# Stages behind the attention slots of a two-layer block: f16 pairs, token-major results, interleaved chunks

### Which function is being tuned?

```python
# x: (2, 1024, 128) float32; 16 heads of 64; hidden width 512; all float32
def attn_a(x):      # causal, 16 heads
    q, k, v = (einsum('bse,hed->bhsd', x, W) + b for W, b in ((Wq, bq), (Wk, bk), (Wv, bv)))
    s = where(causal, q @ k.T / sqrt(64), -inf)
    out = softmax(s) @ v                     # heads side by side: (2, 1024, 1024)
    return out @ Wo + bo
def attn_b(x):      # one head of 128, causal, with a linear bias
    s = (x @ W_qk) @ x.T / sqrt(128) + (kpos - qpos) * alibi_slope
    return softmax(where(causal, s, -inf)) @ (x @ W_v.T)
def ffn(x):
    return relu(x @ w1 + b1) @ w2 + b2
x = x + attn_a(layernorm(x))
x = x + ffn(layernorm(x))
x = x + attn_b(layernorm(x))
x = x + ffn(layernorm(x))                    # same w1, b1, w2, b2
```

### What was edited?

All operands behind the slots become f16 pairs. The weights are scaled by powers of two: their squares are summed on ScalarE in the slot before the last, and gains and inverse gains are made from them on TensorE, VectorE and GpSimd. Wo, w1 and w2 are loaded behind the last projections of the slots (Wo for the second time), and split there rather than at the start. The projections that end a stage take the activations as the stationary operand and the weights as the moving one, 128 tokens at a time, so that the result is token-major and is scaled and added to x straight from PSUM; the bias rows are added to x by GpSimd. The normalisation of the late stages moves from VectorE to ScalarE (xn = rstd * x + shift, with the shift made by GpSimd), h_lo from VectorE to GpSimd, and the second attention's outputs are added to x in one instruction instead of two. The calls of each engine are written out as a list in which chunks of neighbouring stages, and the last slot, are interleaved.

```diff
--- before.py
+++ after.py
-    QB_BANKS, V2_BANKS, OB_BANKS = (0, 5), (1, 4), ((7, 1), (3, 5))
-    MAX_B_AT = (((), (), ()), ((), (0,), (1,)), ((2,), (3,), (4,)), ((5, 6, 7), (), ()))
-    MAX_B_NEXT = ((0,), (1,), (2,), (3,), (4,), (5,), (6, 7), (), ())
-    OB_FIRST = (0, 1)
-    OB_AT = [tuple(r for r in (2 * n + 2, 2 * n + 3) if r < NU) for n in range(FW * CHUNKS + 2)]
-    NORM_STEP = 6
+    LB, QVB = 2, 7
+    TR_BANKS, H_BANKS, H_RING = (3, 4, 7), (5, 6), 8
+    Y_BANKS = ((0, 1), (0, 1), (0, 3))
+    S_BANKS, OB_BANKS = ((5, 6), (3, 4)), ((1, 0), (1, 7))
+    K_ORDER = ((0, 0), (0, 1), (0, 2), (1, 0), (1, 1), (0, 3), (1, 2), (1, 3), (2, 0), (2, 1), (2, 2), (2, 3))
+    k_of = {stage_chunk: n for n, stage_chunk in enumerate(K_ORDER)}
+    LN_ORDER = tuple((0, c) for c in range(4)) + ((1, 0), (1, 1), (1, 2), (2, 0), (2, 1), (1, 3), (2, 2), (2, 3), (3, 0), (3, 1), (3, 2), (3, 3))
+    ln_of = {stage_chunk: n for n, stage_chunk in enumerate(LN_ORDER)}
...
-    wo_hi = sb("wo_hi", [P, OB, E], F32R)
-    wo_lo = sb("wo_lo", [P, OB, E], F32R)
-    w1_hi = sb("w1_hi", [P, F], F32R)
-    w1_lo = sb("w1_lo", [P, F], F32R)
-    w2_hi = sb("w2_hi", [P, FW, E], F32R)
-    w2_lo = sb("w2_lo", [P, FW, E], F32R)
+    wo_hi = sb("wo_hi", [P, OB, E], F16)
+    wo_lo = sb("wo_lo", [P, OB, E], F16)
+    w1_hi = sb("w1_hi", [P, F], F16)
+    w1_lo = sb("w1_lo", [P, F], F16)
+    w2_hi = sb("w2_hi", [P, FW, E], F16)
+    w2_lo = sb("w2_lo", [P, FW, E], F16)
...
+    h32 = sb("h32", [P, H32_RING, BANK], F32)
+    h_hi = sb("h_hi", [P, H_RING, BANK], F16)
+    h_lo = sb("h_lo", [P, H_RING, BANK], F16)
+    qb_hi = sb("qb_hi", [P, T], F16)
+    qb_lo = sb("qb_lo", [P, T], F16)
...
                     store_pair(u // 2 - 1)
-                if u == HEADS - 2:
-
-                    sp.wait_ge(piece_lo, 4 * PAIRS)
+                if u == HEADS - 4:
+
                     for n in range(2):
                         sp.wait_ge(scratch_out[n], 16 * (PP // 2))
                     load_outputs(0)
+                if u == HEADS - 3:
+
+                    sp.wait_ge(piece_lo, 4 * PAIRS)
+                    sp.wait_ge(v_lo_done, VUNITS)
+                    for n in range(2):
+                        sp.wait_ge(k_moved[n], 48 * PAIRS)
+                        sp.wait_ge(q_moved[n], 48 * PAIRS)
+                    sp.dma_start(wo_raw[:, :, :], Wo.rearrange("(k p) e -> p k e", p=P)).then_inc(late_in, 16)
+                    sp.dma_start(w1_raw[:, :], w1).then_inc(late_in, 16)
+                    sp.dma_start(w2_raw[:, :, :], w2.rearrange("(m p) e -> p m e", p=P)).then_inc(late_in, 16)
+                    load_outputs(1)
...
+            for u in range(HEADS - 1):
                 pe_slot(u)
-            for step in range(NU):
-                outputs(HEADS - 1, step)
-
-
-            def turn_result(n):
-
-                pe.wait_ge(yT_ready, n + 1)
-                if n >= 1:
...
+            def turn_block(c, blk):
+
+                n = OB * c + blk
+                if blk == 0:
+                    pe.wait_ge(o_back[c % 2], 16 * (c // 2 + 1))
+                if n == 2:
+                    pe.wait_ge(row_made, 2)
+                    pe.wait_ge(tail_normed, 2)
+                if n >= 3:
+                    pe.wait_ge(ot_lo_done, n - 2)
+                for j in range(CT):
+                    last = nc.tensor.transpose(bank(TR_BANKS[n % 3])[:, P * j:P * (j + 1)], o_in[c % 2][:, blk, j, :], ident[:, :])
+                last.then_inc(ot_full, 1)
+
...
+            def output_tile(c, j):
+
+                if j == 0:
+                    pe.wait_ge(ot_lo_done, OB * (c + 1))
+                    pe.wait_ge(wts_lo_done, 1)
+                result_free(k_of[0, c], j)
+                rows, cols = slice(P * j, P * (j + 1)), slice(P * (j % 2), P * (j % 2) + P)
+                for blk in range(OB):
+                    last = three(bank(Y_BANKS[0][j // 2])[:, cols], oT_hi[:, c % 2, blk, rows], oT_lo[:, c % 2, blk, rows], wo_hi[:, blk, :], wo_lo[:, blk, :],
+                                 start=(blk == 0), stop=(blk == OB - 1))
+                last.then_inc(y_full, 1)
...
+            def hidden(y, m):
+
+                layer, c, n = y // CHUNKS, y % CHUNKS, FW * y + m
+                if m == 0:
+                    pe.wait_ge(xt_lo_done, ln_of[1 + 2 * layer, c] + 1)
+                if n == 0:
                     pe.wait_ge(o_ready, NG * HEADS)
+                    pe.wait_ge(wts_lo_done, 3)
+                if n >= 2:
+                    pe.wait_ge(h_hi_done, n - 1)
+                if y == CHUNKS and m < 2:
+                    pe.wait_ge(s32_done, NU)
+                blk, cols = slice(P * m, P * (m + 1)), slice(BANK * c, BANK * (c + 1))
+                three(bank(H_BANKS[n % 2]), w1_hi[:, blk], w1_lo[:, blk], xT_hi[:, cols], xT_lo[:, cols]).then_inc(h_full, 1)
+
+            def forward(y, j):
+
+                if j == 0:
+                    pe.wait_ge(h_lo_done[y // CHUNKS], FW * (y % CHUNKS + 1))
+                result_free(k_of[1 + y // CHUNKS, y % CHUNKS], j)
+                if y == CHUNKS and j == 0:
+                    pe.wait_ge(ob_read, QT)
+                if y == CHUNKS and j == 2:
+                    pe.wait_ge(s32_done, NU * B)
+                rows, cols = slice(P * j, P * (j + 1)), slice(P * (j % 2), P * (j % 2) + P)
+                for m in range(FW):
+                    r = (FW * y + m) % H_RING
+                    last = three(bank(Y_BANKS[1 + y // CHUNKS][j // 2])[:, cols], h_hi[:, r, rows], h_lo[:, r, rows], w2_hi[:, m, :], w2_lo[:, m, :],
+                                 start=(m == 0), stop=(m == FW - 1))
+                last.then_inc(y_full, 1)
+
+            def queries_b(c):
...
+            turn_block(0, 0)
+            turn_block(0, 1)
+            turn_block(0, 2)
+            outputs(HEADS - 1, 0)
+            outputs(HEADS - 1, 1)
+            turn_block(0, 3)
+            turn_block(0, 4)
+            turn_block(0, 5)
+            outputs(HEADS - 1, 2)
+            turn_block(0, 6)
+            outputs(HEADS - 1, 3)
+            outputs(HEADS - 1, 4)
+            outputs(HEADS - 1, 5)
+            turn_block(0, 7)
+            turn_block(1, 0)
+            outputs(HEADS - 1, 6)
+            turn_block(1, 1)
+            outputs(HEADS - 1, 7)
+            outputs(HEADS - 1, 8)
+            output_tile(0, 0)
+            turn_block(1, 2)
+            turn_block(1, 3)
+            turn_block(1, 4)
+            output_tile(0, 1)
...
+            hidden(7, 2)
+            hidden(7, 3)
+            forward(6, 0)
+            forward(6, 1)
+            forward(6, 2)
+            forward(6, 3)
+            forward(7, 0)
+            forward(7, 1)
+            forward(7, 2)
+            forward(7, 3)
...
+            def tail_squares():
+
+                act.wait_ge(small_in, 80)
+                act.wait_ge(late_in, 48)
+                for n, raw in enumerate((wo_raw, w1_raw, w2_raw, wqk_raw, wv2_raw, b1_sb)):
+                    if n:
+                        act.wait_ge(tail_sq, n)
+                    raw = raw[:]
+                    if len(raw.shape) == 3:
+                        junk = tail_junk[:, 0:raw.shape[1], :]
+                    else:
+                        junk = tail_junk[:, :, :].rearrange("p k e -> p (k e)")[:, 0:raw.shape[1]]
+                    nc.scalar.activation(junk, raw, ACT.Square, accum_out=tail_sums[:, n:n + 1]).then_inc(tail_sq, 1)
+
+            def tail_high(n):
+
+                if n == 0:
+                    act.wait_ge(tail_ready, 1)
+                    act.wait_ge(row_made, 1)
+                hi, raw = ((wo_hi, wo_raw), (w1_hi, w1_raw), (w2_hi, w2_raw), (wqk_hi, wqk_raw), (wv2_hi, wv2_t))[n]
+                nc.scalar.mul(hi[:], raw[:], tail_gains[:, n:n + 1]).then_inc(wts_hi_done, 1)
+
...
+            for u in range(HEADS - 2):
                 act_slot(u)
-
-
-            def result_high(n, bias, scale=1.0):
-
-                if n >= 2:
...
+            def hidden_high(y, m):
+
+                n = FW * y + m
+                act.wait_ge(h_full, n + 1)
+                if n >= H32_RING:
+                    act.wait_ge(h_lo_done[(n - H32_RING) // (FW * CHUNKS)], (n - H32_RING) % (FW * CHUNKS) + 1)
+                if m == 0 and y >= 2:
+                    act.wait_ge(y_full, CT * (k_of[1 + (y - 2) // CHUNKS, (y - 2) % CHUNKS] + 1))
+                src = bank(H_BANKS[n % 2])
+                nc.scalar.activation(h32[:, n % H32_RING, :], src, ACT.Relu, bias=b1_g[:, m:m + 1]).then_inc(h32_done, 1)
+                nc.scalar.activation(h_hi[:, n % H_RING, :], src, ACT.Relu, bias=b1_g[:, m:m + 1]).then_inc(h_hi_done, 1)
...
-                nc.scalar.activation(yT[:, n % 2, :], bank(2 + n % 2), ACT.Identity, bias=bias, scale=scale).then_inc(yT_ready, 1)
...
+            late_norm(ln_of[1, 0])
+            chunk_high(ln_of[1, 0])
+            block_high(2, 0)
+            block_high(2, 1)
+            block_high(2, 2)
+            hidden_high(0, 0)
...
```

(426 more changed lines are left out.)

866 lines of the change are left out of this document (427 added, 439 removed).

### What did one profiled run look like?

How to read it: one execution, slowest core, us unless ns; L and a number is a source line. 1 busy time by engine, 2 the same in 40 slices (tenths; PEclk the granted TensorE clock), 3 DMA queues, 4 the chain that set the end, 5 groups by cost and what they waited for, 6 DMA issues and landing times.

```text
span 596.6 us, 16752 instructions
## 1 busy us (share of the span) xinstructions
PE 550.6 (92%) x6314; PEld 392.8 (66%) x6314; DVE 468.8 (79%) x1440; ACT 458.6 (77%) x877; POOL 400.9 (67%) x382
## 2 busy tenths in 40 slices
PE   4788999899999999999999999989799998789796
PEld 3454666566666766676667667656688776657674
DVE  4578888788888888888888888873378798688674
ACT  3668889889899989998998999889355883264485
POOL 5669899778888888888888888889500231066310
PEclk9989999999999999999999999999899997799799
DMA  8622323233342432333333424304571000000001
GB/s 194 159 54 66 88 82 106 55 90 91 91 107 59 113 98 74 106 92 90 91 84 92 112 55 116 88 31 169 194 240 44 1 1 0 1 1 1 2 19 53
DMA packets 35328, 47.89 MB, mean 80 GB/s; under 512 B 10776, under 2 KB 16688, under 8 KB 35248
## 3 DMA queue, kind: packets, MB, share of 16 engines
q1 hardware_dynamic: 33136, 46.29, 28.7%
q10 hardware_dynamic: 2112, 0.54, 0.5%
HBM read 12.21 MB, written 9.44 MB: 36 GB/s over the span
## 4 chain that ended last, share of the span: by engine, by line
PE 68%; DVE 12%; issue 9%; ACT 8%; POOL 2%; DMA 1%; SPq 0%; DVEq 0%; ACTq 0%; POOLq 0%
PE psum L531 9%; PE psum L587 8%; PE psum L588 8%; PE psum L485 7%; PE psum L487 6%; PE psum L486 6%; PE psum L569 5%; PE psum L567 5%; PE psum L568 5%; PE psum L743 2%; PE psum L590 2%; ACT p L1007 2%; DMA w_raw<-in_L_attn_a_Wk 1%; DVE st_lo L1144 1%; ACT p_hl L1008 1%
## 5 line engine op out<-in xcount | busy, mean ns | idle before, releaser
L1577 POOL TENSOR_TENSOR p_hl<-p,p_hl 128x512 f16<-128x512 f32 x288 | 326.2, 1158 | 46.9 <-ACT p_hl L1008 43.4
L1161 DVE CUSTOM_DVE_ANT_0 max_junk<-psum,mask_s 128x1024 bf16<-128x1024 f32 (+7 forms) x256 | 190.2, 753 | 32.6 <-issue 32.4
L1007 ACT ACTIVATE p<-psum 128x512 f32<-128x512 f32 x288 | 177.0, 615 | 17.1 <-PE psum L590 14.1
L1008 ACT ACTIVATE p_hl<-psum 128x512 f16<-128x512 f32 x288 | 178.1, 618 | 0.0
L567 PE MATMUL psum<-v_all,p_hl 128*128 128x65 f16 x1152 | 125.9, 194 | 2.8 <-POOL p_hl L1577 2.8
L568 PE MATMUL psum<-v_all,p_hl 128*128 128x64 f16 x1152 | 126.0, 193 | 0.0
L587 PE MATMUL psum<-q_hl,k_hh 128*128 128x512 f16 (+3 forms) x384 | 125.4, 327 | 0.5 <-ACT p_hl L1008 0.4
L569 PE MATMUL psum<-v_all,p_hl 128*128 128x65 f16 x1152 | 125.5, 195 | 0.0
L588 PE MATMUL psum<-q_hm,k_l 128*128 128x512 f16 (+3 forms) x384 | 122.1, 327 | 0.0
L567 PEld LDWEIGHTS psum<-v_all,p_hl 128*128 128x128 f16 x1152 | 107.9, 98 | 17.7 <-POOL p_hl L1577 3.0
L568 PEld LDWEIGHTS psum<-v_all,p_hl 128*128 128x128 f16 x1152 | 107.1, 98 | 4.8
(11 more groups left out here) (189 smaller groups left out, 1091.4 us busy)
## 6 DMA issues: line engine op xcount, KB each, us to landing
k_hh<-st_hi SPq DMA_DIRECT2D x64, 128.0 KB, 2.3
o_scratch<-o_sb SPq DMA_DIRECT2D x16, 512.0 KB, 2.6
o_in<-o_scratch SPq DMA_DIRECT2D x4, 2048.0 KB, 8.8
k_l<-st_lo SPq DMA_DIRECT2D x32, 128.0 KB, 2.4
q_hl<-st_hi SPq DMA_DIRECT2D x32, 128.0 KB, 2.3
q_hl<-st_lo SPq DMA_DIRECT2D x32, 128.0 KB, 2.4
q_hm<-st_hi SPq DMA_DIRECT2D x32, 128.0 KB, 2.4
x_sb<-in_L_attn_a_x SPq DMA_DIRECT2D x4, 256.0 KB, 3.8
```

The lines of the kernel that those rows point to most:

```text
L1007: nc.scalar.activation(p32[:, ring_at(u, r), :], src, ACT.Exp, scale=SCALE_A).then_inc(exp_done, 1)
L1008: nc.scalar.activation(p_hl[:, u % 2, 0, BANK * r:BANK * (r + 1)], src, ACT.Exp, scale=SCALE_A).then_inc(phi_done, 1)
L1161: nc.vector.tensor_tensor_reduce(out=max_junk[:, n % 2, 0:cols], in0=max_banks(v, j, 0, cols), in1=mask_s[:, S - cols:S], scale=1.0, scala ...
L1577: nc.gpsimd.tensor_tensor(p_hl[:, u % 2, 1, cols], p32[:, ring_at(u, r), :], p_hl[:, u % 2, 0, cols], ALU.subtract)\
```

### How fast was the old version?

| | us |
|---|---|
| median of 3 runs | 599.29 (599.08 to 599.47) |
| the profiled execution | 598.35 |
| its span in the profile | 596.6 |
| TensorE busy in the span | 550.6 (92%) |
| VectorE (DVE) busy | 468.8 (79%) |
| ScalarE (ACT) busy | 458.6 (77%) |
| GpSimd (POOL) busy | 400.9 (67%) |
| behind the slots, 424.5 to 597.0: busy TensorE, DVE, ACT, POOL | 151.6, 131.3, 97.5, 45.3 |
| yT on ScalarE, 8 with 128x512, one | 0.69 |
| h_lo on VectorE, one of 32 | 0.69 |
| a normalised tile of 128x128 (xn) on VectorE, median | 0.34 |
| four f32 transposes of 128x128 in a row, from the first's start to the next matmul's (474.43 to 474.78) | 0.35 |

### Faster or slower?

Faster: a run takes 3.4% less time than it did.

The changed kernel takes 578.45 us median (578.14 to 579.0, 4 runs) against 599.18 us of the kernel before beside it; ratio 0.9663, 95% interval 0.9637 to 0.969. So it is 3.4% or 20.7 us faster; the spans of the two profiled executions differ by 19.6 us. The time lies inside the forecast range of 556 to 584 us, 8.5 us above the forecast 570 us. The profiled execution took 579.0 us with a span of 577.0 us.

The account below looks back on a forecast made before the run. TensorE was taken to bound the stages behind the slots. Gains of 14 (idle), 7 (clock), 4.2 (turning back) and 4 (early transposes) made 29.2 us; 1 us of squares and 1 us of splits offset: 570 us, between 556 and 584.

Parts of the forecast that it names:

- TensorE bounds the stretch behind the slots: Behind the last of the 32 slots, TensorE is busy 151.6 of 172.5 us, with 20.9 us idle.
- TensorE's matmul time hardly falls by the types.: Matmuls behind the slots: one 512-column fp32r matmul at 0.23 us becomes four f16 ones of 128 columns, 0.22 us.
- Interleaving chunks should fill most of the idle time: 14 of 20.9 us.: Behind the slots, mixing chunks of neighbouring stages fills TensorE's waits at chunk boundaries: 14 of 20.9 us gained.
- the clock: TensorE behind the slots: kept fuller, it keeps its granted clock; 7 of about 9 us lost come back.
- turning the results back goes away: Behind the slots, 48 transposes of results vanish, four in 0.35 us, with their ScalarE and chain waits: 4.2 us.
- the first blocks' transposes in the last slot: Pulling the first block transposes into the last head's products gives perhaps 4 us.
- the squares in slot 30: Squares for the gains on ScalarE in slot 30 add about 3 us, of which 1 shows.
- The start: At the head of the kernel, the early weight splits leave: about 1 us.
- The danger that was named: Behind the slots and in the last ones, fixed engine orders stall on longer chains: 602 us; slower given 0.05.
- GpSimd's load: Behind the slots, GpSimd takes 32 low halves at 1.17 us: 37 us more.
- ScalarE's load: Behind the slots, ScalarE loses 12 evictions but takes 48 normalisations and the squares: from 98 to 119 us.

### Why was the prediction right, and where it was wrong?

The main cause: TensorE's work behind the slots shrank by 20 us (busy 162.8 to 142.4 us), and the interleaving of the stages' chunks kept its idle time from growing. With the f16 types alone, in the old order, TensorE's work fell by 14.7 us but its idle time rose by 8.8, and the kernel took 592.3 us. With all of the change but the interleaving of stages (each stage over its four chunks before the next), TensorE stood idle for 48 us and ran at 0.90 of its clock, and the kernel took 613.0 us. Together they give 578.5 us. The 5.6 us of work that the types don't explain match the turning back of results, which is gone (5.9 us in the run with the types alone). What the interleaving would bring to the old types, and what the token-major form and the normalisations on ScalarE are worth alone, was not run.

The forecast of 570 us lies near the measured 578.5 us in part by luck: it gave nothing for the types, which took 14.7 us off TensorE's work, and 14 us for a fall of the idle time, which did not fall. The two errors have nearly the same size and opposite signs.

- **Right: TensorE bounds the stretch behind the slots, and the kernel gets clearly faster.** Stretch and TensorE's busy time fell by the same 20 us. The forecast gain of 29 us was 8.5 us too large.
- **Wrong: "TensorE's matmul time hardly falls by the types."** It was priced with one pair of starts, 0.23 us for a 512-column fp32r matmul in a full stream against 4 x 0.055 us, and that pair was right: f16 takes 0.216 us for 512 columns, fp32r 0.232. But 0.016 us less for each of 360 matmuls of 512 columns is already about 5.8 us (an estimate from these two distances). And the kernel has other shapes: a 128-column matmul of the second attention's values comes every 0.11 us in fp32r and every 0.056 us in f16, both at full clock. By the types alone, what the clock gave back included, the values fell from 7.9 to 4.4 us and the maxima from 8.0 to 5.5. The output projection and the turning of its blocks together fell only from 37.1 to 35.6 us. In all it is 14.7 us by the types (3.9 of them because 13.3 us ran at half clock instead of 21.2), where the sum had none. A weight load takes 98 ns in f16 and 188 ns in fp32r; whether that is why the short matmuls gain most was not tried.
- **Wrong: "Interleaving chunks should fill most of the idle time: 14 of 20.9 us."** The idle time stayed: 23.7 and 23.5 us. The interleaving did its work against gaps that the change itself opens. Cheaper matmuls expose the other engines' latency (32.4 us idle with the types alone). And a token-major tile needs all four low halves of its chunk, where the feature-major form began with the first one: of the 48.4 us idle without the interleaving, 12.6 were waits for low halves and 10.1 for normalised chunks. A part that repairs the cost of its neighbours doesn't show as a fall in the idle row.
- **Right within about 1 us: the clock.** It was given 7 us. The matmuls at half clock took 21.2 us before and 9.4 us after; at full clock they would take half, so 5.9 us came back. The clock fell after thin stretches in both traces: in the kernel before TensorE was busy 7.4 of the 10 us from 490 to 500 us and then had 0.69, in the changed one 7.2 of the same 10 us and then 0.66.
- **Right in kind, too small: turning the results back goes away.** It was given 4.2 us, from four transposes in 0.35 us; measured 5.4 us up to the start of the next matmul. That reading leaves out 0.085 us by which an fp32r matmul behind four transposes takes longer. With it four transposes cost 0.44 us.
- **Left out: the f32 transposes that remain.** They took 16.9 us before and 22.9 us after, as distances between starts. About 3 of these 6 us are only counting: 38 fp32r matmuls behind such transposes took the 0.085 us just named. Another 1.3 us are half clock.
- **Right in size, not clear of noise: the first blocks' transposes in the last slot.** Given 4 us; with them put behind the last head's products the kernel took 581.8 us, 3.4 us more, and TensorE was idle 4.6 us longer.
- **Too small: the squares in slot 30.** "3 us, of which 1 shows"; they took 3.8 us on ScalarE, and the slot grew by 2.9 us. The start gave back 2.0 us instead of 1.
- **The danger that was named, stalls of the engines' fixed orders and a time of 602 us, did not come in this order.** GpSimd's load rose from 56 to 115 us, where the forecast had 37 us more: the low halves took 36.8 us, and the bias rows added on GpSimd another 15.2 us that it had left out. ScalarE's load rose by 8 us. Each low half takes 1.16 us on GpSimd instead of 0.69 on VectorE. Without the interleaving that cost 7.8 us, or 10 us by the ratios (613.0 us with GpSimd, 605.2 us with VectorE). In the interleaved order the engine makes no difference that can be measured: 579.2 us with all 32 on VectorE, 576.6 us with the last 16, 578.5 us with none. What bounds the interleaved order's remaining 23 us of idle time wasn't isolated; TensorE's waits in it are spread over twelve or more kinds, none above 2.1 us in sum.

### What carries over to other kernels?

When work is taken from the bounding engine, ask in the same sum where its waits go: here 14.7 us less work gave 5.6 us of time until the order of the stages was changed too. Price every shape of a group of matmuls by the distance between starts, the short ones above all, not one well-streamed pair, and count a group of transposes together with the matmul behind it. Squares or other side work put in one piece into a full slot cost nearly their length here (3.8 us put in, 2.9 us seen).

### What did the runs show of the hardware?

Four f32 transposes of 128x128 among fp32r matmuls seem to cost 0.35 us up to the next start, and 0.44 us among f16 matmuls. They are not dearer among the f16 ones: the rest stands in the next matmul. First the kernel before, then the run with the types alone, each from one group of four transposes to the next, in the output projection:

```profile
430.65 0.60 PE L743 MATMUL psum<-ident,o_in 128*128 128x128 f32 x4
431.01 0.48 PE L485 MATMUL psum<-oT_hi,wo_hi 128*128 128x512 f32 x1
431.33 0.39 PE L486 MATMUL psum<-oT_hi,wo_lo 128*128 128x512 f32 x1
431.56 0.39 PE L487 MATMUL psum<-oT_lo,wo_hi 128*128 128x512 f32 x1
431.79 0.60 PE L743 MATMUL psum<-ident,o_in 128*128 128x128 f32 x4
```

```profile
433.45 0.60 PE L743 MATMUL psum<-ident,o_in 128*128 128x128 f32 x4
433.89 0.38 PE L485 MATMUL psum<-oT_hi,wo_hi 128*128 128x512 f16 x1
434.11 0.38 PE L486 MATMUL psum<-oT_hi,wo_lo 128*128 128x512 f16 x1
434.32 0.38 PE L487 MATMUL psum<-oT_lo,wo_hi 128*128 128x512 f16 x1
434.54 0.60 PE L743 MATMUL psum<-ident,o_in 128*128 128x128 f32 x4
```

The transposes start 0.109 us apart in both. The fp32r matmul starts 0.03 us behind the fourth and then takes 0.32 us to the next start, where the others take 0.23. The f16 matmul starts 0.11 us behind the fourth and takes 0.22 us like the others. The whole round, four transposes and three matmuls, takes 1.13 us in fp32r and 1.09 us in f16. The difference is the three matmuls' 0.016 us each, and a transpose costs 0.109 us beside either type. In the changed kernel the 128 transposes of the output blocks took 16.4 us (1.7 of them at half clock), 0.128 us apiece; what makes up the rest over 0.109 us was not tried.
